# Second product of tile 1's last feed-forward: activations as the moving operand, in three split passes

**Trace summary.** The page is one execution under the profiler, slowest core; times in us unless marked ns, Lnnn a source line. Parts: engine busy times, 40 slices in busy tenths (PEclk is TensorE's granted clock), DMA queues, the critical chain, the costliest instruction groups (busy, mean ns, idle before and its releaser), DMA issues.

```text
span 290.9 us, 6333 instructions; the slowest of 8 cores (289.5 to 290.9 us)
## 1 busy us (share of the span) xinstructions
PE 267.7 (92%) x1987; PEld 207.1 (71%) x1987; DVE 209.1 (72%) x578; ACT 172.1 (59%) x424; POOL 78.3 (27%) x72
## 2 busy tenths in 40 slices
PE   7998777998999978889999699999999999999994
PEld 3742454444788755558887586777989899999994
DVE  0526679698787979999989777888555868555553
ACT  2566958879866755887758744678423433333430
POOL 2134037676575554521455220000000100000000
PEclk9999999999999999999999999999999999999999
DMA  6999300000000000000000000000000000000000
GB/s 183 279 310 336 117 2 0 0 1 3 1 2 0 3 1 0 3 0 2 2 1 3 0 0 3 0 2 1 2 2 0 3 36 0 2 3 0 1 2 36
DMA packets 2080, 9.81 MB, mean 34 GB/s; under 512 B 240, under 2 KB 384, under 8 KB 1536
## 3 DMA queue, kind: packets, MB, share of 16 engines
q1 hardware_dynamic: 2048, 9.41, 10.4%
HBM read 8.88 MB, written 0.52 MB: 32 GB/s over the span
## 4 chain that ended last, share of the span: by engine, by line
PE 77%; DVE 11%; issue 5%; ACT 5%; POOL 1%; DVEq 0%; ACTq 0%; POOLq 0%
PE ps L682 20%; PE ps L448 10%; PE ps L449 8%; PE ps L450 8%; PE ps L595 7%; PE ps L500 4%; DVE x L1004 3%; PE ps L545 3%; PE ps L645 3%; PE ps L527 2%; PE ps L455 2%; DVE mx L810 2%; PE ps L634 2%; PE ps L625 2%; ACT kp L720 2%
## 5 line engine op out<-in xcount | busy, mean ns | idle before, releaser
L796 ACT ACTIVATE work<-ps 128x512 f32<-128x512 f32 x64 | 38.5, 603 | 61.9 <-PE ps L450 59.8
L682 PEld LDWEIGHTS ps<-w_sb,work 128*128 128x128 f32 x512 | 65.6, 191 | 7.5 <-issue 3.2
L682 PE MATMUL ps<-w_sb,work 128*128 128x128 f32 x512 | 67.3, 276 | 0.3 <-DVE x_in L1023 0.3
L1012 DVE SCALAR_TENSOR_TENSOR work<-work,ps 128x512 f32<-128x512 f32 x64 | 42.6, 681 | 21.7 <-ACT work L796 21.5
L1079 POOL TENSOR_TENSOR work<-work 128x512 f32<-128x512 f32 x32 | 40.9, 1278 | 40.4 <-ACT work L784 40.4
L1004 DVE SCALAR_TENSOR_TENSOR x<-ps,r,x 128x128 f32<-128x128 f32 x128 | 35.9, 343 | 5.5 <-PE ps L595 4.3
L595 PEld LDWEIGHTS ps<-w,work 128*128 128x128 f32 x256 | 32.1, 191 | 9.0 <-issue 7.7
L595 PE MATMUL ps<-w,work 128*128 128x128 f32 x256 | 35.1, 280 | 2.1 <-POOL work L1079 2.1
L781 ACT ACTIVATE work<-work 128x512 f32<-128x512 f32 x32 | 20.3, 633 | 24.0 <-DVE work L991 24.0
L1052 POOL TENSOR_TENSOR rs<-vv,minus_half 128x4 f32<-128x4 f32 (+1 forms) x8 | 9.7, 1214 | 87.2 <-DVE vv L867 84.3
L991 DVE TENSOR_SCALAR work<-ps,packed 128x512 f32<-128x512 f32 x32 | 23.8, 744 | 3.9 <-PE ps L450 3.9
(11 more groups left out here) (142 smaller groups left out, 471.2 us busy)
## 6 DMA issues: line engine op xcount, KB each, us to landing
work<-w SPq DMA_DIRECT2D x1, 2048.0 KB, 16.7
w_sb<-w SPq DMA_DIRECT2D x1, 2048.0 KB, 24.7
work<-w10T SPq DMA_DIRECT2D x1, 1024.0 KB, 10.9
w<-w20T SPq DMA_DIRECT2D x1, 1024.0 KB, 19.5
ex<-qk SPq DMA_DIRECT2D x1, 512.0 KB, 3.8
ctx_t<-ctxT SPq DMA_DIRECT2D x2, 256.0 KB, 7.6
x_in<-x SPq DMA_DIRECT2D x2, 256.0 KB, 8.9
pt<-vo SPq DMA_DIRECT2D x1, 512.0 KB, 7.3
```

Source lines behind the costliest of these rows:

```text
L682: mm = pe.matmul(BANK[yb][:, P * s:P * s + P], s1[:, j % 4, P * s:P * s + P], w21_sb[:, j, :], start=(c == 0 and s == 0), stop=(c == C1 - ...
L796: act.activation(th1[:, j % 2, :], BANK[b], ACT.Tanh, scale=0.5).then_inc(th1_ready[t], 1)
L1012: dve.scalar_tensor_tensor(out=s1[:, j % 4, :], in0=th1[:, j % 2, :], scalar=1.0, in1=BANK[hb], op0=ALU.add, op1=ALU.mult).then_inc(free[h ...
```

**Old kernel.**

| what | value |
|---|---|
| time, median of 3 | 292.5 us |
| the profiled execution: its own time / its span | 292.52 us / 290.9 us |
| PE busy | 267.7 us (92%) |
| DVE, ACT, POOL busy | 209.1 us (72%), 172.1 us (59%), 78.3 us (27%) |
| granted TensorE clock, mean of each core | 0.997 to 1.0 |
| ACT tanh of a step (L796), 128x512, x64 | 603 ns |
| DVE `s1` of a step (L1012), 128x512, x64 | 681 ns |
| POOL multiply of the first feed-forward (L1079), 128x512, x32 | 1278 ns |
| store of a tile, issue to landing, x2 | 2.1 us |

**Computes.**

```python
D, F, E = 128, 512, 8
logits = einsum('bsd,ed->bse', x, choice)
weights = softmax(logits)
k_w, k_idx = top_k(weights, 2)
cwt = sum(one_hot(k_idx, E) * k_w[..., None], axis=-2).reshape(B*S, E)
for e in range(E):
    h = silu(xt @ W1[e]) @ W2[e]      # 128 -> 512 -> 128
    y = y + cwt[:, e:e+1] * h
return y                              # caller: x = x + ffn(layernorm(x))
```

**Patch.** The step list of tile 1's last feed-forward is a new one (`second_experts_turned`). Its second product has the weights as the stationary operand and the activations as the moving one, 512 tokens, in three fp32r passes. The activations are split for that: a copy to the high part on ScalarE (`hi1`), a subtraction for the low part (`lo1`) on GpSimd, for the last two steps on VectorE. The weights `w21` are split once, in four parts (`w21s`), a copy on ScalarE and a subtraction on GpSimd each. The result has features on the partitions, so the routing values are transposed (`rT1`), stored to DRAM and read back spread over all partitions; `acc1` becomes a multiplication and an addition of 128x512 each, and the sum is transposed back at the end (`aT`), added to x and stored in two halves. `y1` follows `h1` by four steps instead of three. x_in, x1 and x3 become one buffer, x_at, written in place; rT moves into zT, and the low parts of `w21` lie in part in the buffer of A_hi and A_lo. MERGE is another table, with a stream 6 for `w21s`. Tile 0's last feed-forward stays as it was.

```diff
-def second_routes():
+def second_routes(t):
 
     return [("oT", 0), ("wo", 0), ("res1", 0), ("ln_stats", 4), ("ln_apply", 4), ("T", 4), ("gate", 1),
-            ("route_a", 1), ("route_b", 1), ("route_c", 1)]
+            ("route_a", 1), ("route_b", 1), ("route_c", 1)] + [("rT1", 0)] * t
...
+def second_experts_turned():
+
+    steps = []
+    for j in range(E1 * C1 + LAG):
+        if j < E1 * C1:
+            steps += [("h1", j)]
+        if 0 <= j - 1 < E1 * C1:
+            steps += [("s1", j - 1), ("hi1", j - 1)]
+        if 0 <= j - 2 < E1 * C1:
+            steps += [("lo1", j - 2)]
+        if 0 <= j - 4 < E1 * C1:
+            steps += [("y1", j - 4)]
+        if 0 <= j - LAG and (j - LAG) % C1 == C1 - 1:
+            steps += [("acc1", (j - LAG) // C1)]
+    return steps + [("aT", 0), ("store", 0), ("aT", 1), ("store", 1)]
...
-           + [of(t, second_experts()) for t in range(TILES)])
...
+           + [of(0, second_experts()), of(1, second_experts_turned()), of(1, [("w21s", p) for p in range(SUBS)])])
...
+def lo_on_dve(j):
+
+    return j > 29
...
-        x_in = per_tile("x_in", [P, SUBS, D])
-        x1 = per_tile("x1", [P, SUBS, D])
-        x3 = per_tile("x3", [P, SUBS, D])
-        acc = x_in
+        x_at = per_tile("x_at", [P, SUBS, D])
...
-        rT = sb("rT", [E0, TILE])
+        rT = [turned[0:E0, :] for turned in zT]
...
+        s1t = work[:, 0:6, :]
+        W11 = E1 * C1 // SUBS
+        s1_hi = [sb("s1_hi_0", [P, TILE], F32R), sb("s1_hi_1", [P, TILE], F32R), in_hi[0]]
+        s1_lo = [sb("s1_lo_0", [P, TILE], F32R), in_lo[0]]
+        part_hi = [(w10_lo if p // 2 else w10_hi)[:, W11 * (p % 2):W11 * (p % 2) + W11, :] for p in range(SUBS)]
+        part_lo = [(w21_end if p // 2 else A)[:, W11 * (p % 2):W11 * (p % 2) + W11, :] for p in range(SUBS)]
+        r_b = kp
+        accT = zT[1]
+        added = z[1][:, :, :].rearrange("p s d -> p (s d)")
+        r_rows = nc.dram_tensor("r_rows", [1, E1 * TILE], F32, kind="Internal").ap()
...
+        def rest_of_s1(eng, j):
+
+            eng.wait_ge(hi_ready, j + 1)
+            if j >= 2:
+                wait_y1_done(eng, j - 2)
+            elif j == 1:
+                wait_full(eng, banks_of("h1", E1 * C1 - 1, 0)[0], "h1", E1 * C1 - 1, 0)
+            return eng.tensor_tensor(s1_lo[j % 2][:, :], s1t[:, j % 6, :], s1_hi[j % 3][:, :].bitcast(F32), ALU.subtract)
...
+                if name == "rT1":
+
+                    wait_emptied(sp, 0, name, j, t)
+                    sp.dma_start(r_rows.rearrange("a (e n) -> (a e) n", n=TILE), rT[t][0:E1, :]).then_inc(r_sent, 16)
+                    sp.wait_ge(r_sent, 16)
+                    for i in range(E1 // 2):
+                        sp.dma_start(r_b[:, 2 * i:2 * i + 2, :].rearrange("p a n -> p (a n)"),
+                                     r_rows[:, 2 * TILE * i:2 * TILE * i + 2 * TILE].broadcast_to([P, 2 * TILE])
+                                     ).then_inc(r_spread[i], 16)
...
+                    sp.dma_start(out[t][:, 2 * j:2 * j + 2, :], x_at[t][:, 2 * j:2 * j + 2, :]).then_inc(stored, 16)
...
+                elif name == "rT1":
+                    pe.wait_ge(route_ready[t], 2)
+                    wait_free(pe, b, name, j, t)
+                    for n in range(SUBS):
+                        mm = pe.transpose(BANK[b][0:E1, P * n:P * n + P], r1[t][:, n, :], ident[:, :])
+                    mm.then_inc(full[b], 1)
...
+                elif name == "aT":
+                    pe.wait_ge(acc_ready, E1 - 1)
+                    wait_free(pe, b, name, j, t)
+                    for n in range(2):
+                        at = P * (2 * j + n)
+                        mm = pe.transpose(BANK[b][:, P * n:P * n + P], accT[:, at:at + P], ident[:, :])
+                    mm.then_inc(full[b], 1)
...
+                elif name == "y1" and t:
+
+                    c = j % C1
+                    yb = banks_of(name, j - c + C1 - 1, t)[0]
+                    wait_lo(pe, j)
+                    if c == 0:
+                        wait_free(pe, yb, name, j + C1 - 1, t)
+                    if j % W11 == 0:
+                        pe.wait_ge(w21_split, j // W11 + 1)
+                    hi, lo = s1_hi[j % 3][:, :], s1_lo[j % 2][:, :]
+                    w_hi, w_lo = part_hi[j // W11][:, j % W11, :], part_lo[j // W11][:, j % W11, :]
+                    pe.matmul(BANK[yb], w_lo, hi, start=(c == 0), stop=False)
+                    pe.matmul(BANK[yb], w_hi, hi, start=False, stop=False)
+                    pe.matmul(BANK[yb], w_hi, lo, start=False,
+                              stop=(c == C1 - 1)).then_inc(full[yb] if c == C1 - 1 else y1_done, 1)
...
+                    act.activation(s1t[:, j % 6, :] if t else th1[:, j % 2, :], BANK[b], ACT.Tanh,
+                                   scale=0.5).then_inc(th1_ready[t], 1)
+                elif name == "hi1":
+                    wait_emptied(act, banks_of("h1", j, t)[0], "h1", j, t)
+                    if j >= 3:
+                        wait_y1_done(act, j - 3)
+                    elif j == 2:
+                        wait_full(act, banks_of("h1", E1 * C1 - 1, 0)[0], "h1", E1 * C1 - 1, 0)
+                    act.activation(s1_hi[j % 3][:, :], s1t[:, j % 6, :], ACT.Copy).then_inc(hi_ready, 1)
...
+                    act.activation(part_hi[j], w21_sb[:, W11 * j:W11 * j + W11, :], ACT.Copy).then_inc(w21_hi_done, 1)
...
+                elif name == "lo1" and lo_on_dve(j):
+                    rest_of_s1(dve, j).then_inc(lo_by_dve, 1)
+                elif name == "s1" and t:
+
+                    hb = banks_of("h1", j, t)[0]
+                    dve.wait_ge(th1_ready[t], j + 1)
+                    dve.scalar_tensor_tensor(out=s1t[:, j % 6, :], in0=s1t[:, j % 6, :], scalar=1.0, in1=BANK[hb],
+                                             op0=ALU.add, op1=ALU.mult).then_inc(free[hb], 1)
...
+                elif name == "acc1" and t:
+                    last = C1 * j + C1 - 1
+                    yb = banks_of("y1", last, t)[0]
+                    wait_full(dve, yb, "y1", last, t)
+                    if j % 2 == 0:
+                        dve.wait_ge(r_spread[j // 2], 16)
+                    if j > 1:
+                        dve.wait_ge(acc_ready, j - 1)
+                    dve.tensor_tensor(added if j else accT[:, :], BANK[yb], r_b[:, j, :], ALU.mult).then_inc(free[yb], 1)
+                    if j:
+                        wait_emptied(dve, yb, "y1", last, t)
+                        if j == 1:
+                            wait_emptied(dve, banks_of("y1", C1 - 1, t)[0], "y1", C1 - 1, t)
+                        dve.tensor_tensor(accT[:, :], accT[:, :], added, ALU.add).then_inc(acc_ready, 1)
+                elif name == "aT":
+                    wait_full(dve, b, name, j, t)
+                    flat = x_at[t][:, 2 * j:2 * j + 2, :].rearrange("p s d -> p (s d)")
+                    dve.tensor_tensor(flat, BANK[b][:, 0:2 * P], flat, ALU.add).then_inc(free[b], 1)
...
+                    pool.tensor_tensor(part_lo[j], w21_sb[:, W11 * j:W11 * j + W11, :], part_hi[j].bitcast(F32),
+                                       ALU.subtract).then_inc(w21_split, 1)
+                elif name == "lo1" and not lo_on_dve(j):
+                    rest_of_s1(pool, j).then_inc(lo_by_pool, 1)
```

More of the change, by code:

```diff
@@ L48 @@
 LOW = -3.0e38
+LAG = 6
 UNREAD = (TILE, TILE, 2 * P)
@@ L173, in attention @@
     return (steps + first_keys(t) + first_scores(t) + first_routes(t) + second_keys() + second_scores()
-            + second_routes())
+            + second_routes(t))
 STREAMS = ([of(t, attention(t)) for t in range(TILES)] + [of(t, first_experts()) for t in range(TILES)]
-           + [of(t, second_experts()) for t in range(TILES)])
[L181 to L186, removed]
+           + [of(0, second_experts()), of(1, second_experts_turned()), of(1, [("w21s", p) for p in range(SUBS)])])
+MERGE = ("000000000000000000000000000000000000001000010101111100100101110001111122212211101111222222111122"
+         "121212212112221122122222221122222212222222122211222222222222221202220122110010103013330330333333"
+         "333003333000030000003303330330303333330333330333330333333300333333333033131330301144044441441044"
+         "014144401444444144444144144444414444414444414441141441414441416666444414441444144444441444444414"
+         "441444414414414444441414441414515515454545145555555555555555555555555555555555555555555555555555"
+         "555555555555555555555555555555555555555555555555555555555555555555555555555555555555555555555555"
+         "55555555555555555")
 def woven():
@@ L211, in banks_of @@
         return [2 + j]
-    if name in ("k1", "q1", "gate", "oT"):
+    if name in ("k1", "q1", "gate", "oT", "rT1"):
         return [0]
@@ L227, in banks_of @@
         return [4] if j == SUBS - 1 else []
+    if name == "aT":
+        return [5 + j]
     if name == "h1":
@@ L260, in sems @@
             return [sem(f"{name}_{t}") for t in range(TILES)]
```

(96 more changed lines are left out.)

**After the run.** Slower: a run takes 2.0% more time than it did.

The changed kernel takes 299.36 us (median of 4, 297.09 to 299.7) against 292.75 us for the kernel before, run beside it. Ratio 1.0195, 95% interval 1.0144 to 1.0246: slower, where 289.3 us was forecast.

A forecast was written before the change was run, and what follows sets the result against it. TensorE was taken to bound tile 1's last feed-forward. The sum was 292.5 - 6.1 + 1.6 + 0.4 + 0.5 + 0.4 = 289.3 us, with a range of 287.3 to 292.6 us.

The forecast's parts named there:

- everything ahead of the turned product: Ahead of tile 1's last feed-forward: no term in the sum; the weights' split was to fall where GpSimd idles.
- The rival that it named, GpSimd setting the pace: Each subtraction with waits takes 1.6 us, no step gets shorter, about 295 us; slower by over 0.2% had chance 0.17.
- the last low parts: At the end, the last low part comes 3.2 us behind the last first product, against 2.8 us of TensorE work: +0.4 us.
- Shorter steps: Tile 1's last feed-forward: a step takes 1.40 us instead of 1.59, saving 6.1 us over 32 steps.
- GpSimd just keeps the pace: In those steps, subtracting 512 columns takes GpSimd about 1.3 us with waits, barely below the 1.40 us step.
- The end: After the last products: 1.6 us more for the added closing work and 0.4 us more for the last low part.
- The part for the accumulation, the transposes and the half additions: At the end, multiplication, addition, two transposes and two half additions take about 2.8 us instead of 1.13: 1.6 us more.
- The routing transposes and the start: Transposes of the routing values cost 0.5 us; uneven steps and the start cost another 0.4 us.

**Why the prediction was wrong.**

**The main cause: the reordered first half of the schedule leaves TensorE so idle in places that its clock falls to half.** The changed kernel took 299.36 us against 292.75. The kernel before with only the first 281 table entries of the changed kernel took 298.57 us, a ratio of 1.0190 against 1.0195 for the whole change, without any of the turned product. The changed kernel with those entries put back took 293.16 us, and with unread products in five idle stretches and the new table left as it was 294.28 us. So 6.2 us of the 6.6 us lost belong to the table: 5.1 us went when the clock stayed full, 1.1 us are later steps. In the changed kernel TensorE idled 1.64, 1.65 and 1.59 us within 11 us around 99 to 109 us, where it had idled 0.56, 1.15 and 0.82. The filler products (products that nobody reads, run where TensorE would idle) that had stood ahead of one of these waits had moved behind it; no run put these alone back. Six of eight cores then ran at half the full clock (1.2 instead of 2.4 GHz) for stretches, up to three of them in 298 us, and spans went from 292.5 us on a core without one to 297.8 us on a core with three. The Trainium skill ("TensorE: Matmul & The Clock Gate", Part 1: The HAM clock gate) says that the array's clock is passed in full or halved by how busy it has recently been; the runs agree: with 25 more products that nobody reads the clock stayed full until the end, and the kernel took 294.28 us in place of 299.36.

**The failed step: everything ahead of the turned product was put at no change.** The forecast summed only what happens in tile 1's last feed-forward and took the first 225 us and a clock of 1.0 over unchanged, although the diff replaces the whole order table. No term stood for it; it measures 6.2 us. The rival that it named, GpSimd setting the pace (about 295 us), was not the main cause. But the table is not all: with the old first half the kernel took 293.16 us, still 3.9 us over the forecast of 289.3. Two terms inside the turned part were too favourable as well: the pace of the steps (1.4 us) and the last low parts (2.1 us). Without the low parts, which removes both, the kernel took 289.32 us.

**Shorter steps: right in mechanism, too large in sum.** A step of 1.40 us instead of 1.59 was forecast and 1.39 to 1.40 measured. But only the first half of the steps kept it. The 15 steps from the 17th first product to the last took 22.3 us, where they had taken 23.9 and take 21.0 when the pace is kept. First to last first product took 44.3 us where it had taken 48.5, 4.2 us less; at the full pace it takes 42.9. So the lost pace is 1.4 us. The rest of the distance to the 6.1 us forecast is work that changed its place, such as the routing transposes, which now lie in this stretch.

**GpSimd just keeps the pace: right alone, wrong beside VectorE.** Its subtraction takes 1.30 us. But once per expert VectorE adds two operands that both lie in SBUF. Five of the seven additions started beside a subtraction; they take 1.6 to 1.8 us instead of 0.69, and the next subtraction 1.6 instead of 1.3. With the same number of additions reading PSUM the steps stayed at 1.40 us and the kernel took 1.4 us less. The Trainium skill ("SBUF — State Buffer", "Who interferes with whom") states this: a VectorE instruction with two SBUF inputs and a GpSimd one that reads SBUF exclude each other. The trace agrees: an addition that started beside a subtraction ended 0.55 us after it (262.00 against 261.45 us), which is most of the 0.69 us that one takes alone. The forecast used 0.69 us, the duration of a VectorE subtraction that had run beside no GpSimd subtraction.

**The end: forecast 2.0 us longer, measured 4.1 to 4.3.** The end is counted from the last first product. The part for the accumulation, the transposes and the half additions was right: without the low parts the end is 9.8 us, against 8.2 before, 1.6 us more as forecast. The part for the last low parts was given 0.4 us and measures 12.3 - 9.8 = 2.5 us. The forecast had the last low part end 3.2 us behind the last first product, the bare latency of one; it ended 4.6 us behind it. The last stretched addition makes the next copy and subtraction late, TensorE waits 0.60, 0.67 and 0.25 us for low parts among its last four second products, and the last low part itself waits 0.64 us for the second product two steps earlier to give its buffer back. How the 2.5 us divide between these is not shown.

**The rest.** The routing transposes and the start were given 0.9 us. From the last transposes of tile 1's activations to its first product measures 0.6 us more (4.1 against 3.5), and the transposes of the routing values lie inside the 44.3 us. With the old first half it adds up by the profiled spans: -4.2 + 0.6 + 4.1 = 0.5 us, 291.4 against 290.9. The turned product, left in the old order, gains nothing: a ratio of 1.0025 (1.0004 to 1.0046), 0.7 us slower.

**What to carry to other kernels.**

A new schedule table is a change of the whole kernel: compare TensorE's idle stretches over all of it, and see where its filler products have gone, before pricing the part that the change is about. Read spans and clock by core: cores that did the same work and differ by a clock dip give its price. When work moves to GpSimd, look for VectorE instructions with two SBUF inputs beside it, and with a ring of two buffers count the last few steps as a chain.

**What the runs showed of the hardware.**

- The clock fell to half behind places where TensorE had idled for 1.2 to 1.9 us at a time, with work between. Such a wait does not always do it: the kernel before has waits of 1.62 and 1.37 us within 5 us and kept the full clock. In one execution of the changed kernel two cores kept the full clock until the end, and six others, with the same instructions, lost it for one to three stretches. By the mean clocks core 6 spent about (0.993 - 0.968) x 2 x 297.8 = 15 us more at half clock than core 5 (an estimate), and took 5.3 us longer (297.8 against 292.5).
- A broadcast of the routing values from DRAM to all partitions, four transfers of 512 KB that landed 6.1 us after their issue (median), was on time: no wait of VectorE for it shows in the list of waits.
- The fp32r passes run 0.23 us apart when all are fp32r. In the kernel before, the pass behind fp32 pieces took 0.31 us, and turning the second product took that away as well.
